# Gated cross-attention with routed experts on one core: x statistics, ctx row products and the last sums placed elsewhere

**Profiler page.** The page is one execution under the profiler, slowest core; times in us unless marked ns, Lnnn a source line. Parts: engine busy times, 40 slices in busy tenths (PEclk is TensorE's granted clock), DMA queues, the critical chain, the costliest instruction groups (busy, mean ns, idle before and its releaser), DMA issues.

```text
span 563.2 us, 7796 instructions
## 1 busy us (share of the span) xinstructions
PE 523.1 (93%) x2798; PEld 450.2 (80%) x2798; DVE 359.6 (64%) x756; ACT 276.5 (49%) x511; POOL 260.2 (46%) x209
## 2 busy tenths in 40 slices
PE   8999999999979759989799799999999999999866
PEld 7888888788768548678578699999889899999745
DVE  5976646488684418996465637576666747575255
ACT  6654128496865546215255735445364534544121
POOL 2321346454750000043827293938658392956550
PEclk9999999999999889989889899999999999999988
DMA  5569620137658447691599251271816336120112
GB/s 173 169 195 321 238 106 10 66 112 251 208 196 312 158 184 243 245 362 54 194 367 341 104 179 67 77 279 45 278 71 236 138 133 243 57 74 22 55 40 109
DMA packets 48565, 94.49 MB, mean 168 GB/s; under 512 B 2944, under 2 KB 21504, under 8 KB 48400
## 3 DMA queue, kind: packets, MB, share of 16 engines
q1 hardware_dynamic: 45936, 85.34, 43.5%
q10 hardware_dynamic: 2592, 8.66, 4.6%
HBM read 75.12 MB, written 18.87 MB: 167 GB/s over the span
## 4 chain that ended last, share of the span: by engine, by line
PE 55%; DMA 12%; DVE 11%; ACT 11%; issue 5%; POOL 4%; POOLq 0%; SPq 0%; DVEq 0%; ACTq 0%
PE ps L1368 16%; PE ps L1476 13%; PE ps L1495 10%; DMA xbuf<-in_x 9%; PE ps L1437 5%; PE ps L1400 4%; PE ps L1457 4%; ACT xbuf L711 3%; POOL xs L492 2%; ACT xbuf L716 2%; PE ps L1466 2%; DVE cfree L1103 1%; DMA cn_raw<-in_ctx 1%; ACT a L616 1%; ACT ring L616 1%
## 5 line engine op out<-in xcount | busy, mean ns | idle before, releaser
L1400 PE MATMUL ps<-ring,lhs 128*128 128x512 f32 x672 | 162.3, 402 | 16.1 <-DVE ring L934 12.4
L1400 PEld LDWEIGHTS ps<-ring,lhs 128*128 128x128 f32 x672 | 128.9, 194 | 48.2 <-DVE ring L934 15.2
L1476 PE MATMUL ps<-art,xnt 128*128 128x288 f32 x768 | 109.4, 299 | 0.8 <-DVE xs L1131 0.8
L1476 PEld LDWEIGHTS ps<-art,xnt 128*128 128x128 f32 x768 | 104.3, 190 | 2.1 <-DVE xs L1131 1.6
L1495 PE MATMUL ps<-bt,zs 128*128 128x512 f32 x336 | 84.7, 402 | 7.5 <-DVE xs L934 5.4
L1368 PE MATMUL ps<-wq,wk 128*128 128x512 f32 x384 | 87.3, 389 | 0.9 <-ACT wq L646 0.9
L1368 PEld LDWEIGHTS ps<-wq,wk 128*128 128x128 f32 x384 | 72.0, 188 | 15.9 <-ACT wk L616 1.0
L1495 PEld LDWEIGHTS ps<-bt,zs 128*128 128x128 f32 x336 | 63.0, 192 | 20.5 <-DVE xs L934 5.7
L934 DVE TENSOR_TENSOR ring<-bq,ring 128x512 fp32r<-128x512 f32 x40 | 41.4, 1057 | 37.1 <-ACT ring L616 37.0
L492 POOL TENSOR_TENSOR cn<-cn_raw,cn 128x512 fp32r<-128x512 f32 x32 | 42.4, 1349 | 41.3 <-ACT cn L616 41.3
L492 POOL TENSOR_TENSOR a<-a,a 128x512 f32<-128x512 f32 x8 | 12.9, 1640 | 84.3 <-DVE a L934 84.3
(11 more groups left out here) (146 smaller groups left out, 770.4 us busy)
## 6 DMA issues: line engine op xcount, KB each, us to landing
bq<-in_ctx_t SPq DMA_DIRECT2D x8, 1024.0 KB, 7.7
xbuf<-in_x ACTq DMA_DIRECT2D x16, 512.0 KB, 3.4
g_scratch<-a SPq DMA_DIRECT2D x8, 1024.0 KB, 5.3
xt<-in_x_t SPq DMA_DIRECT2D x8, 1024.0 KB, 7.1
gb<-g_scratch SPq DMA_DIRECT2D x8, 1024.0 KB, 9.5
xs<-in_x SPq DMA_DIRECT2D x16, 512.0 KB, 4.4
cn_raw<-in_ctx SPq DMA_DIRECT2D x16, 512.0 KB, 8.6
out_x<-xs SPq DMA_DIRECT2D x32, 256.0 KB, 2.1
```

The lines of the kernel that those rows point to most:

```text
L1400: last = nc.tensor.matmul(ps[:, s % 2 * 4 + b, :], lhs[m][:, a, k, b * P:(b + 1) * P], ring[:, k, c, :], start=(k == 0 and q == 0), stop=( ...
L1476: last = nc.tensor.matmul(ps[:, 2 * i + h, 0:ZC], xnt[i][:, a, k, :], art[:, c, k, h, :], start=(n < 2), stop=(n >= 46))
```

**Starting point.**

- median of 3 runs: 566.82 us (564.24 to 567.98)
- the profiled execution: 565.05 us, span 563.2 us
- mean granted PE clock: 0.971 of full
- PE busy: 523.1 us (93%)
- DVE, ACT, POOL busy: 359.6, 276.5, 260.2 us
- ACT idle ahead of the first pass over an x row, for its DMA: 28.6 us in 12 waits
- ACT idle in the first stage, for PE to use a `wk` chunk: 36.1 us
- one x row of 512 KB, from issue to landing: 3.4 us (median)
- PE waiting for the low part of the ring (DVE): 12.4 us in 6 waits
- share of the chain of waits in DMA of x rows: 9%

**Computes.**

```python
Q = layernorm(x) @ Wq.T + bq
K = ctx @ Wk.T + bk
x = x + tanh(g_xattn) * softmax(Q @ K.T / sqrt(1024)) @ ctx      # per batch of 128
n = layernorm(x)
s = (n @ Wq_w.T) @ keys.T                                        # 64 experts
gate = softmax over the 16 largest of s, 0 elsewhere
z = n @ A_w.T                                                    # 64 experts x rank 8
x = x + tanh(g_ffn) * 2 * ((z * gate) @ B_w.T)
```

**Change tried.** Six blocks of x rows get buffers of their own, are loaded by SP between the loads of the first stage, and their statistics are taken by ACT in the second half of that stage. The ten others are taken one in each of slots 1 to 10, each loaded at the end of the slot before. The ctx row products go one a slot in slots 1 to 7, three in slots 8 and 9 and one in slots 10 to 12. The inverse deviation of the first norm is computed in slot 11 instead of slot 9. `cn0` lies over `xt0`, and two loads of ctx rows are issued at other places of SP's program. In the first pair of the third stage three splits of `bt` stand earlier on ACT. For the last but one pair POOL's and ACT's part of the output sums goes to DVE, as it was for the last pair, and PE runs the last half of the expert inputs ahead of that pair's first output product.

```diff
-        C_OF_SLOT = {1: (0,), 2: (1,), 3: (2,), 4: (3,), 6: (4,), 8: range(5, 9), 9: range(9, 13), 10: (13, 14),
-                     11: (15,)}
+        C_OF_SLOT = {1: (0,), 2: (1,), 3: (2,), 4: (3,), 5: (4,), 6: (5,), 7: (6,), 8: (7, 8, 9), 9: (10, 11, 12),
+                     10: (13,), 11: (14,), 12: (15,)}
         def c_rows(t):
-            return cbuf if t < 5 else cfree[(t - 5) % 4]
+            return cfree[(t - 7) % 4] if 7 <= t < 15 else cbuf
+        XEARLY = 6
+        xearly = [at(f"xearly{i}", (64, 68, 112, 116, 120, 124)[i], [P, D]) for i in range(XEARLY)]
+        def x_rows(t):
+            return xearly[t] if t < XEARLY else xbuf
-        cn0 = at("cn0", 192, [P, 2, D], f32r)
+        cn0 = at("cn0", 100, [P, 2, D], f32r)
...
# SP, first stage
                 if k >= 2:
+                    t = k - 2
+                    sp.dma_start(xearly[t][:], x[t * P:(t + 1) * P, :]).then_inc(xe_in[t], 16)
                     sp.wait_ge(wq_lo, 2 * (k - 1))
                     sp.wait_ge(u_acc, k - 1)
# SP, slots
-                for t in C_OF_SLOT.get(s, ()):
-                    if 0 < t < 5:
-                        sp.wait_ge(c_done, t)
-                        load_c(t)
+                if 1 <= s <= 6:
+                    sp.wait_ge(c_done, s)
+                    load_c(s)
                 if s == 8:
+                    sp.wait_ge(c_done, 7)
+                    load_c(15)
                     sp.wait_ge(sl_done, Q4 * 8)
-                    for t in range(5, 9):
+                    for t in range(7, 11):
                         load_c(t)
...
                 if m == P4:
+                    sp.wait_ge(ring_lo, 4 * (7 * pr + P4) + 4)
                     if pr + 1 < NPR:
-                        sp.wait_ge(ring_lo, 4 * (7 * pr + P4) + 4)
                         load_b(pr + 1, B21)
+                    else:
+                        load_cn(0, 0)
                     sp.wait_ge(c22_set, 4 * (pr + 1))
                     store_c(pr, 3, a2).then_inc(c22_st, 16)
...
                     load_xs(0, 1)
-                    sp.wait_ge(c_done, 5)
+                    sp.wait_ge(sc_done, 1)
                     load_cn(0, 1)
-                if s == 12:
-                    sp.wait_ge(ring_lo, 4 * (7 + P4) + 4)
-                    load_cn(0, 0)
-                    sp.wait_ge(sc_done, 1)
                     load_gb(1)
# POOL, output sums: only while p < NPAIR - 1
-                if 1 <= p < NPAIR:
+                if 1 <= p < NPAIR - 1:
...
# ACT, first stage
             for n in range(KD + 2, 2 * KD):
                 split_wk(n)
+                stats1(n - KD - 2)
+                if n == 12:
+                    act.wait_ge(x_done, 2)
                 if n >= 12:
                     split_left(P1, n - 12, q11)
+            act.wait_ge(x_done, XEARLY)
             for k in range(Q4):
                 split_right(0, k)
# ACT, slots
-                if s == 0:
-                    load_x(0)
-                if 1 <= s <= 8:
-                    stats1(2 * s - 2)
...
-                if 1 <= s <= 8:
-                    load_x(2 * s - 1)
+                if 1 <= s <= NT - XEARLY:
+                    stats1(XEARLY + s - 1)
...
-                if 1 <= s <= 8:
-                    stats1(2 * s - 1)
-                if 1 <= s < 8:
-                    load_x(2 * s)
+                if s < NT - XEARLY:
+                    load_x(XEARLY + s)
# ACT, pairs
+                if p == 0:
+                    split_bt(P5)
+                    split_bt(P4)
                 if p + 1 < NPAIR:
                     normalize(p + 1, 0)
+                if p == 0:
+                    split_bt(P3)
...
# DVE
                 if s == 11:
+                    dve.wait_ge(x_done, NT)
+                    rstd_of(rs1, x1_var[:], 1.0 / D, NT)
                     softmax_head(0)
...
-                if s == 9:
-                    dve.wait_ge(x_done, NT)
-                    rstd_of(rs1, x1_var[:], 1.0 / D, NT)
...
+            def way_out(q, then):
+                dve.wait_ge(op1_set, q + 1)
+                tt(x_of(q, 0, 0), x_of(q, 0, 0), o_p1[:], ALU.add).then_inc(v11_set, 1)
+                take_o11(q)
+                if then:
+                    top_scores(q + 1, 1)
+                    gate_z(q + 1, 1)
+                take_ou2(q)
+                dve.wait_ge(ou2_set, q + 1)
+                dve.wait_ge(oe_set, q + 1)
+                tt(o_e[:], o_u2[:], o_e[:], ALU.add).then_inc(ou3_set, 1)
+                tt(x_of(q, 0, 1), x_of(q, 0, 1), o_u2[:], ALU.add).then_inc(v12_set, 1)
+                dve.wait_ge(o_done, o_count(q, P5))
+                dve.wait_ge(v12_set, 2 * q + 1)
+                tt(x_of(q, 0, 1), x_of(q, 0, 1), ps[:, o_banks(P5), :], ALU.add).then_inc(v12_set, 1)
+                own.done(tt(x_of(q, 1, 1), x_of(q, 1, 1), ps[:, o_banks(P5), :], ALU.add))
+                dve.wait_ge(ou3_set, q + 1)
+                tt(x_of(q, 1, 0), x_of(q, 1, 0), o_e[:], ALU.add).then_inc(v21_set, 1)
+                tt(x_of(q, 1, 1), x_of(q, 1, 1), o_e[:], ALU.add).then_inc(o22_set, 1)
+                take_o21(q)
+                if not then:
+                    take_o12(q)
...
# PE, pairs
+                if p == NPAIR - 1:
+                    experts_in(p, 1)
                 if p >= 1:
                     if p >= 2:
                         pe.wait_ge(o12_set, q)
                     out_product(q, P1)
...
                     if p >= 1:
-                        pe.wait_ge(oy_set, q + 1)
+                        if p == NPAIR - 1:
+                            pe.wait_ge(o22_set, q + 1)
+                        else:
+                            pe.wait_ge(oy_set, q + 1)
                     transpose_z(p, 1)
```

More of the change, by code:

```diff
@@ L130, in gated_xattn_moe @@
         cn_raw = [at(f"cn_raw{i}", 148 + 8 * i, [P, D]) for i in range(2)]
-        cn0 = at("cn0", 192, [P, 2, D], f32r)
-        cn0_raw = at("cn0_raw", 196, [P, D])
+        cn0 = at("cn0", 100, [P, 2, D], f32r)
+        cn0_raw = at("cn0_raw", 104, [P, D])
         xs = [at(f"xs{i}", 160 + 8 * i, [P, 2, D]) for i in range(3)]
@@ L191, in gated_xattn_moe @@
         c11_st, c22_st, c21_st, c12_st = (sem(n) for n in ("c11_st", "c22_st", "c21_st", "c12_st"))
-        c_in = sems("c_in", 4)
+        c_in, xe_in = sems("c_in", NT), sems("xe_in", XEARLY)
         x_in, c_done, x_done, x1s_sum, x1s_mean = (
             sem(n) for n in ("x_in", "c_done", "x_done", "x1s_sum", "x1s_mean"))
-        gb_in, xt_in = sem("gb_in"), sem("xt_in")
+        gb_in, xt_in = sem("gb_in"), sems("xt_in", 2)
         cn_in, xs_in = sems("cn_in", 2), sems("xs_in", 2)
@@ L327, in load_c @@
             def load_c(t):
-                sp.dma_start(c_rows(t)[:], ctx[t * P:(t + 1) * P, :]).then_inc(c_in[t % 4], 16)
+                sp.dma_start(c_rows(t)[:], ctx[t * P:(t + 1) * P, :]).then_inc(c_in[t], 16)
             def store_c(pr, q, src):
@@ L342, in load_xt @@
                              x_t[:, 2 * p * P:2 * (p + 1) * P].rearrange("(k p) t -> p k t", p=P))\
-                    .then_inc(xt_in, 16)
+                    .then_inc(xt_in[p > 0], 16)
             def load_cn(p, i):
@@ L365, in _ @@
                 pr, m = divmod(s, 7)
-                for t in C_OF_SLOT.get(s, ()):
-                    if 0 < t < 5:
-                        sp.wait_ge(c_done, t)
-                        load_c(t)
+                if 1 <= s <= 6:
+                    sp.wait_ge(c_done, s)
+                    load_c(s)
                 if s == 8:
+                    sp.wait_ge(c_done, 7)
+                    load_c(15)
                     sp.wait_ge(sl_done, Q4 * 8)
-                    for t in range(5, 9):
+                    for t in range(7, 11):
                         load_c(t)
                 if s in (9, 10):
-                    for t in range(4 * s - 27, min(4 * s - 23, NT)):
+                    for t in ((11, 12, 13), (14,))[s - 9]:
                         sp.wait_ge(c_done, t - 3)
@@ L590, in _ @@
                         .then_inc(zc_lo, 1)
-                    pool.wait_ge(op1_set, q + 1)
-                    tt(x_of(q, 0, 0), x_of(q, 0, 0), o_p1[:], ALU.add).then_inc(v11_set, 1)
+                    if p < NPAIR - 1:
+                        pool.wait_ge(op1_set, q + 1)
+                        tt(x_of(q, 0, 0), x_of(q, 0, 0), o_p1[:], ALU.add).then_inc(v11_set, 1)
                 if p + 2 < NPAIR:
                     split_cn(p + 2, 0)
-                if 1 <= p < NPAIR:
+                if 1 <= p < NPAIR - 1:
                     q = p - 1
@@ L668, in split_right, with load_x, stats1 @@
                 copy(ring[:, k, 0, :], right_raw(s)[:, k, :], ring_hi)
+            def load_x(t):
+                act.wait_ge(x_done, t)
+                act.dma_start(xbuf[:], x[t * P:(t + 1) * P, :]).then_inc(x_in, 16)
+            def stats1(t):
+                rows = x_rows(t)
+                if t < XEARLY:
+                    act.wait_ge(xe_in[t], 16)
+                else:
```

(38 more changed lines are left out.)

**Predicted.** The prediction took TensorE, busy 93% of the span, to bound the kernel. It subtracted 21 us for the second stage and 1.5 us at the end from 566.8, giving 544.3, say 545 us; range 537 to 554 us.

**After the run.** Run time went down by 3.5%.

The changed kernel takes 545.39 us (543.2 to 550.25, 4 runs) against 565.72 us (564.24 to 567.98, 4 runs): a ratio of 0.9649, 95% interval 0.9575 to 0.9724. The profiled execution took 545.35 us, its span is 543.3 us, the mean granted clock 0.98.

The account below looks back on a forecast made before the run.

Parts of the forecast that it names:

- The mechanism: Second stage: ScalarE splits right operands in order and stands still between splits for x rows requested only after the last.
- the 8.45 us: Second stage: given as ScalarE's longest wait for a row of x, asked for only when the last was done.
- the 6.31 us: Near the end of the second stage: ScalarE's wait for a ctx row, issued behind a wait for VectorE's sums.
- the sum: Whole kernel: 566.8 - 21 - 1.5 = 544.3, say 545 us.
- some 27 us: Second stage: TensorE's 19.0 us idle plus 8.5 us stretched busy time could come back; 21 taken as won.
- VectorE would stay nearly full in slots 8 to 10: Second stage: VectorE, busy 24.26 of 27 us in slots 9 and 10, stays nearly full, so 6 us are left.
- the respaced ctx columns: Second stage: VectorE loses a column in each of slots 8 to 10; no separate size within the 21 us.
- the earlier ctx row: Near the second stage's end: the ctx row's issue moves ahead of VectorE's sums; no separate size.
- the early rows would hold up weight loads: First stage, slower case: six rows each delay a weight load by 3.4 us (20 us); about 574 us, doubted.
- the respaced norm: The respaced first norm, counted as nothing in the sum.
- The end: Kernel's end: TensorE waits 5.41 us for GpSimd's sums; its two adds become VectorE's, counted as 1.5 us.
- 8.5 us: Second stage: TensorE's busy time stretched by a granted clock of 0.86 to 0.95 in three of four stretches.

**Why the time fell, and where the prediction was right and wrong.**

The main cause: before, ScalarE stood still in slots 1 to 8 of the second stage for x rows that it had only just asked for (28.6 us in 12 waits; 2.5 us after the change). As it splits the right operands of TensorE's matmuls, which go through a small ring, in the same queue, TensorE went idle and then ran at a lower granted clock. With these waits alone taken away (the rows loaded once, ScalarE's work unchanged) the kernel took 543.2 us instead of 565.5 and its second stage 172.6 us instead of 197.3. With the new x statistics alone in the old kernel it took 545.0 us, as with the whole change (545.4), and with all the rest of the change but not these 566.0 us, no different from before. So the x statistics are the whole net gain; which part of it needs the six blocks in the first stage, and which the loads a slot ahead, was not tried apart.

Point by point:

- The mechanism, ScalarE's in-order wait for x rows, was named before the run and holds. Two figures beside it were misread: the 8.45 us given as ScalarE's longest wait for an x row, and the 6.31 us for a ctx row, run from the load's issue to its landing; ScalarE itself stood still for 7.41 and 4.87 us of them. Neither is a term of the sum.
- Its size was too low. Of some 27 us that it counted as lost in the second stage the prediction took 21 as won, because VectorE would stay nearly full in slots 8 to 10. Measured: 25.8 us (197.34 to 171.55). VectorE's full stretch before (24.26 of 27 us) was work put off by late rings, as its waits for ScalarE's ring parts suggest (60.9 us before, 28.7 after); in the changed kernel it was busy 20.92 of 28 and 22.78 of 27 us, and TensorE did not wait for it there. With the x rows loaded once and all of VectorE's columns left in place, the 540 matmuls ran unbroken too.
- Wrong was to count the respaced ctx columns (VectorE's products over the ctx rows) and the earlier ctx row among the reasons. The ctx row did come earlier (ScalarE's waits for ctx rows fell from 5.3 to 0.4 us), but TensorE's wait at that place only changed its cause: 3.58 us for VectorE's sums before, 3.11 us for GpSimd's low part of the ctx rows after. The change without the x statistics left the second stage at 197.0 us, and the x statistics without these moves brought it to 171.9 us.
- Wrong was to leave the first stage as it was. The prediction asked whether the early rows would hold up weight loads through the DMA, and doubted it; rightly, as the first 288 matmuls, beside which all six rows are loaded, took 65.56 us without a break, 228 ns each as before. It did not ask what stands behind the statistics on ScalarE. From step 12 on GpSimd's queue has the low part of the left operand ahead of that of the weights, and the left operand's high part now stood behind 2.55 us of statistics. TensorE waited 3.6 us in four steps and the stage grew by 4.5 us. With the left operand put ahead of the statistics the stage was back at 94.2 us and the kernel at 541.6 us.
- Wrong was to count the respaced norm as nothing: its stretch, from the first transpose of the second norm of pairs 0 and 1 to the scores of pair 2, grew by 4.1 us. Three splits, moved earlier on ScalarE, let GpSimd's matching operations run beside VectorE's chain of tiny ones; two of these, on 2 values a partition each, took 2.30 us instead of 0.16, and a third, on 64 values, 1.78 instead of 0.22. TensorE waited 7.4 us in two places where it had waited 0.5 and 2.06. With GpSimd held back a little, two other operations were caught (2.10 and 2.29 us) and the time stayed at 544.7 us; with GpSimd held back behind the gates, ScalarE's order unchanged, the stretch fell from 37.2 to 31.4 us, 3.3 of them idle time of TensorE and the rest its clock.
- The end was sized at 1.5 us and gave 2.8: TensorE's last wait for the output sums fell from 5.41 us to 2.38 and 0.72. The prediction named only the sums; another wait of 2.11 us, for GpSimd's low part of the gated values ahead of the last but one pair's first output product, is gone too, where the expert inputs now come first. The new sums and the earlier expert inputs were not tried apart.

So the predicted 545 us was met partly by chance: the two gains were larger than thought by 4.8 and 1.3 us, and two losses of 4.5 and 4.1 us were not foreseen.

The Trainium skill, page "SBUF — State Buffer", section "Who interferes with whom", says that a VectorE instruction with two SBUF inputs contends with a GpSimd instruction that reads SBUF, and that the loser blocks for the whole instruction. The trace agrees: 2.30 us for an operation on 2 values beside a GpSimd operation of 2.35 us, while, with GpSimd held back a little, VectorE's product of 512 columns that takes one input from PSUM kept its 0.69 us beside one.

**What to carry to other kernels.**

Where one engine feeds the pace of another, look in its queue for a load that is asked for only when it is needed: not standing still for it was worth some 25 us of the second stage here, and the respacing of the ctx work none that could be measured. Work moved into an engine's idle time is free only if nothing behind it in that queue is awaited; follow the next engine's queue one step on, as the order there turned 2.55 us of filler into a wait of 0.3 to 1.4 us in each of four steps here. And before GpSimd's work is moved, see which of VectorE's short operations will run beside it.

**What the runs showed of the hardware.**

- VectorE operations on 1 to 64 values a partition that started beside a GpSimd operation of 2.35 us ended with it: they took 1.78 to 2.30 us, alone 0.16 to 0.25 us. Held were operations with two SBUF inputs and a `tensor_scalar` whose scalar is read from SBUF. Not held beside such an operation were a reciprocal (0.16 us), a maximum (0.23 us), a match and replace (0.21 us) and a `tensor_scalar` with a constant (0.15 us). The kernel before has one hold-up too (2.13 us on 2 values, ahead of the norm of pair 1); TensorE had matmuls to run beside it and waited 0.52 us.
- After TensorE had idled 4.75 us eight transposes took 1.97 us, at a granted clock of 0.50; with GpSimd held back, after 0.49 us, the same eight took 1.09 us, at 1.00. So idle time was paid for twice there: the lower of the clock's two levels (1.2 and 2.4 GHz) came behind it. Of the 25.8 us that the second stage gained, 16.1 us were idle time of TensorE (20.6 to 4.5 us) and 9.7 us busy time of the same matmuls (176.7 to 167.0 us); the granted clock of the windows before (0.86 to 0.95) had given 8.5 us for the latter, an estimate.
- The lower level did not always follow. In five of the kernels TensorE waited the same 3.11 us for GpSimd's low part of the ctx rows; the 12 matmuls behind it took 2.97, 2.98, 4.38, 4.55 and 5.46 us. A difference of up to 2.5 us between two stretches can be the clock alone.
